# Attention in four large units instead of eight small ones, with the low-part splits on GpSimd

## What was changed

A unit now has the same four key/value heads and two query heads each, but both batch rows: 4 units, 512 columns a head. Each of the four heads has a PSUM bank of its own (`s_all[:, u, :]`) and is computed on its own row tile; one unit fills all four score banks, so the next unit's scores wait for the whole `exps` of this one. `scores` is one step of 8 matmuls, `exps` and `attend` have two halves of two heads each. The values' result and the sums go to two banks (`bank_y`, `bank_d`), used by every unit. The negated maximum and its rest (`neg_max`, `neg_part`) and the normalized y now lie in PSUM; the copy of the block maximum is written as a reduction over one element. POOL does the `split_lo` of all 16 chunks of Wq and Wo and no longer of two context chunks, and none of `y_lo`. N_WARM is 18 instead of 24. The order tables are new.

```diff
-UNITS = tuple((j, pair, b) for j in range(J) for pair in range(G // 2) for b in range(NB))
+UNITS = tuple((j, pair) for j in range(J) for pair in range(G // 2))
-UQ = 2 * P
+UQ = NB * 2 * P
-N_WARM = 24
+N_WARM = 18
...
 POOL_STEPS = (
-    ("inv_std", 0), ("split_lo", 4), ("inv_std", 1), ("split_lo", 6), ("split_lo", 10), ("split_lo", 15),
+    ("inv_std", 0), ("inv_std", 1), ("split_lo", 9), ("split_lo", 10), ("split_lo", 11), ("split_lo", 12),
...
-    bank_y = [nc.alloc_psum_tensor(f"bank_y{i}", [P, 2, UQ], F32) for i in range(2)]
+    bank_y = nc.alloc_psum_tensor("bank_y", [P, UQ], F32)
+    bank_d = nc.alloc_psum_tensor("bank_d", [P, UQ], F32)
+    turned, neg_max, neg_part = bank_d[:, 0:P], bank_d[:, P:P + HD], bank_d[:, P + HD:P + 2 * HD]
...
-            def exps(n):
+            def exps(n, h):
                 act.wait_ge(max_added, n + 1)
                 if n >= 2:
-                    act.wait_ge(pv_done, n - 1)
-                act.activation(pt[n % 2][:, :, :], scores_of(n), ACT.Exp,
+                    act.wait_ge(pv_done, 2 * (n - 2) + h + 1)
+                act.activation(pt[n % 2][:, 2 * h:2 * h + 2, :], s_all[:, 2 * h:2 * h + 2, :], ACT.Exp,
...
-                dve.tensor_copy(block_max[:, :, LO, :], block_max[:, :, HI, :]).then_inc(block_max_ready, 1)
+                if h == 1:
+                    dve.wait_ge(block_max_found, 2 * n + 2)
+                    dve.tensor_reduce(block_max[:, :, LO, :], block_max[:, :, HI, :].unsqueeze(3), AX,
+                                      ALU.max).then_inc(block_max_ready, 1)
...
-                dve.tensor_copy(neg_hi[:, :], neg_max[:, :]).then_inc(neg_hi_ready, 1)
+                dve.tensor_copy(neg_hi[:, :], neg_max).then_inc(neg_hi_ready, 1)
...
-                dve.tensor_tensor(yn[n % 2][:, :], bank_y[n % 2][:, 0, :], inv[:, :], ALU.mult).then_inc(yn_ready, 1)
+                dve.tensor_tensor(bank_y[:, :], bank_y[:, :], inv[:, :], ALU.mult).then_inc(yn_ready, 1)
...
+            def scores(n):
+                j, pair = UNITS[n]
+                pe.wait_ge(q_ready, j * G + 2 * pair + 2)
+                if n == 0:
+                    pe.wait_ge(k_ready, J)
+                    pe.wait_ge(v_ready, NB)
                 else:
-                    pe.wait_ge(qk_half_done, n + 1)
+                    pe.wait_ge(exp_done, 2 * n)
+                for b in range(NB):
+                    for u in range(U4):
+                        rows = slice(u * HD, (u + 1) * HD)
+                        last = pe.matmul(s_all[:, u, b * BQ:(b + 1) * BQ], kt[rows, j, b * P:(b + 1) * P],
...
             def turn_max(n):
                 pe.wait_ge(block_max_ready, n + 1)
+                if n:
+                    pe.wait_ge(total_ready, n)
...
+            def attend(n, h):
+                pe.wait_ge(exp_done, 2 * n + h + 1)
+                if n:
+                    pe.wait_ge(y_ready, n)
```

More of the change, by code:

```diff
@@ L81 @@
[L81 to L85, removed]
+    ("split_hi", 5), ("xt_out", 0, 1), ("split_hi", 6), ("split_hi", 7), ("split_hi", 8), ("split_hi", 9),
@@ new lines @@
+    ("xt_out", 1, 0), ("xt_out", 1, 1), ("split_hi", 10), ("split_hi", 11), ("k_out", 0), ("k_out", 1),
+    ("q_out", 0), ("split_hi", 12), ("q_out", 1), ("split_hi", 13), ("split_hi", 14), ("q_out", 2),
+    ("q_out", 3), ("split_hi", 15), ("exps", 0, 0), ("exps", 0, 1), ("split_hi", 16), ("q_out", 4),
+    ("split_hi", 17), ("split_hi", 18), ("split_hi", 19), ("split_hi", 20), ("split_hi", 21), ("split_hi", 22),
+    ("split_hi", 23), ("q_out", 5), ("exps", 1, 0), ("exps", 1, 1), ("y_out", 0), ("q_out", 6),
@@ L92 @@
[L92 to L96, removed]
@@ L97 @@
-    ("spread_max", 5), ("inverse", 4), ("key_max", 6), ("y_norm", 4), ("y_lo", 3), ("x2_add", 1),
-    ("spread_max", 6), ("inverse", 5), ("key_max", 7), ("y_norm", 5), ("x2_add", 2), ("y_lo", 5),
-    ("spread_max", 7), ("inverse", 6), ("y_norm", 6), ("x2_add", 3), ("y_lo", 6), ("inverse", 7),
[3 rows of a table removed]
-    ("ffn_out", 0, 1), ("x2t_out", 1, 1), ("ffn_out", 1, 0), ("ffn_out", 1, 1), ("ffn_out", 1, 2),
+    ("make_masks",), ("split_lo", 0), ("split_lo", 1), ("x_stats", 0), ("split_lo", 2), ("x_norm", 0),
@@ new lines @@
+    ("split_lo", 3), ("split_lo", 4), ("xt_out", 0, 0), ("split_lo", 5), ("xt_out", 0, 1), ("split_lo", 6),
+    ("x_stats", 1), ("split_lo", 7), ("x_norm", 1), ("split_lo", 8), ("xt_out", 1, 0), ("xt_out", 1, 1),
+    ("v_out", 0), ("v_out", 1), ("make_scale",), ("key_max", 0, 0), ("key_max", 0, 1), ("spread_max", 0),
+    ("key_max", 1, 0), ("totals", 0), ("key_max", 1, 1), ("inverse", 0), ("spread_max", 1), ("y_norm", 0),
+    ("y_lo", 0), ("key_max", 2, 0), ("key_max", 2, 1), ("totals", 1), ("inverse", 1), ("spread_max", 2),
@@ L104 @@
+    ("y_norm", 1), ("y_lo", 1), ("key_max", 3, 0), ("key_max", 3, 1), ("totals", 2), ("x2_add", 0),
+    ("inverse", 2), ("spread_max", 3), ("y_norm", 2), ("x2_add", 1), ("y_lo", 2), ("x2_add", 2), ("totals", 3),
[3 rows of a table added]
+    ("ffn_out", 0, 0), ("x2t_out", 1, 0), ("x2t_out", 1, 1), ("ffn_out", 0, 1), ("ffn_out", 1, 0),
+    ("ffn_out", 1, 1), ("ffn_out", 1, 2),
 )
@@ L112 @@
[L112 to L122, removed]
@@ new lines @@
+    ("q_head", 4, 0, 2), ("add_max", 0), ("q_head", 4, 2, 8), ("attend", 0, 0), ("scores", 1),
+    ("attend", 0, 1), ("q_head", 5, 0, 8), ("q_head", 6, 0, 2), ("turn_max", 1), ("q_head", 6, 2, 8),
+    ("add_max", 1), ("q_head", 7, 0, 6), ("scores", 2), ("q_head", 7, 6, 8), ("attend", 1, 0),
+    ("attend", 1, 1), ("project", 0, 0, 2), ("turn_max", 2), ("add_max", 2), ("scores", 3), ("attend", 2, 0),
+    ("attend", 2, 1), ("project", 0, 2, 4), ("project", 1, 0, 1), ("turn_max", 3), ("project", 1, 1, 4),
@@ L263, in wait_split @@
             engine.wait_ge(raw_lo_dve, i + 1 - sum(c < i for c in LO_BY_POOL))
[L265 to L270, removed]
     def y_part(n, part):
[L273 to L277, removed]
+        j, pair = UNITS[n]
+        return y_s[:, j, 2 * pair:2 * pair + 2, part, :].rearrange("p g (b q) -> p b g q", b=NB)
+    y_sum = bank_y[:, :].rearrange("p (b g q) -> p b g q", b=NB, g=2)
     def split_low(engine, i, done):
@@ L360, in _ @@
                     load_ffn()
-                elif step == "y_lo":
-                    y_low(pool, *i, y_lo_pool)
         @block.scalar
@@ L399, in y_out @@
                 act.wait_ge(yn_ready, n + 1)
[L400 to L401 removed]
+                act.activation(y_part(n, HI), y_sum, ACT.Copy).then_inc(y_hi, 1)
             def scale_ffn():
@@ L596, in _ @@
                 elif step == "y_lo":
-                    y_low(dve, *i, y_lo_dve)
+                    y_lo(*i)
                 elif step == "x2_add":
@@ L758, in ffn, with keep_warm @@
                         last.then_inc(ffn_done, 1)
+            def keep_warm(count):
+                for _ in range(count):
+                    pe.transpose(bank_b[:, 0:P], ident[:, :], ident[:, :])
             pe.wait_ge(const_made, 2)
-            for _ in range(N_WARM):
-                pe.transpose(bank_b[:, 0:P], ident[:, :], ident[:, :])
+            keep_warm(N_WARM)
             for step, *i in PE_STEPS:
```

196 lines of the change are left out of this document (84 added, 112 removed), and 6 rows, old and new, of the table DVE_STEPS.

## What the kernel has to compute

```python
x = x + xattn(layernorm(x), ctx, ctx, Wq, bq, Wk, bk, Wv, bv, Wo, bo)
x = x + ffn(layernorm(x), kernel, scale)
# xattn: 32 query heads of 32 columns, 8 key/value heads (4 query heads share one)
scores = einsum('bhgqd,bhkd->bhgqk', Q, K) / sqrt(32)
y = einsum('bhgqk,bhkd->bhgqd', softmax(scores), V) ; y @ Wo + bo
# ffn: the last 205 of 1024 inputs are multiplied by -4, then x_ei @ kernel, times scale
```

## The kernel as it stood

| What | us |
|---|---|
| Median of 3 runs (131.65 to 132.49) | 132.47 |
| The profiled execution's own time | 132.19 |
| Its span, first to last instruction, core 7 (slowest) | 130.4 |
| PE busy (matmuls) | 113.6 |
| DVE busy | 86.4 |
| ACT busy | 45.3 |
| POOL busy | 36.8 |
| DMA queues' share of the span, q1 and q0 | 41.2% |

### One profiled run, no edit

How to read it: one execution, slowest core, us unless ns; L and a number is a source line. 1 busy time by engine, 2 the same in 40 slices (tenths; PEclk the granted TensorE clock), 3 DMA queues, 4 the chain that set the end, 5 groups by cost and what they waited for, 6 DMA issues and landing times.

```text
span 130.4 us, 1933 instructions; the slowest of 8 cores (127.3 to 130.4 us)
## 1 busy us (share of the span) xinstructions
PE 113.6 (87%) x752; PEld 84.1 (65%) x752; DVE 86.4 (66%) x146; ACT 45.3 (35%) x62; POOL 36.8 (28%) x36
## 2 busy tenths in 40 slices
PE   5938999999999699839997609999999999899992
PEld 5927997999789376825476206375756888545461
DVE  1267679773479848994199997498796757661422
ACT  3124594735245187703914104031554100303000
POOL 6010651440002509946972980002000001010000
PEclk9995599999999999975699995599999999999999
DMA  4999999999854130792000039400000000002222
GB/s 96 191 288 305 328 289 349 329 314 320 292 167 161 39 124 0 200 216 74 0 0 0 5 116 404 123 0 0 0 0 5 0 0 0 0 3 80 85 81 80
DMA packets 5945, 16.51 MB, mean 127 GB/s; under 512 B 560, under 2 KB 1072, under 8 KB 5936
## 3 DMA queue, kind: packets, MB, share of 16 engines
q1 hardware_dynamic: 4896, 14.29, 35.9%
q0 software_dynamic: 1040, 2.10, 5.3%
HBM read 14.29 MB, written 1.05 MB: 118 GB/s over the span
## 4 chain that ended last, share of the span: by engine, by line
PE 60%; DVE 23%; DMA 6%; issue 5%; ACT 3%; SPq 1%
PE s_all L755 10%; PE bank_a L724 9%; PE bank_b L724 9%; PE bank_a L653 7%; DMA raw<-kvx 6%; PE s_all L674 5%; DVE block_max L494 4%; PE bank_y L705 4%; DVE neg_hi L507 3%; DVE mx L514 3%; PE s_all L617 3%; PE bank_b L653 3%; PE bank_y L708 3%; PE s_all L628 3%; DVE neg_part L509 3%
## 5 line engine op out<-in xcount | busy, mean ns | idle before, releaser
L395 ACT ACTIVATE pt<-s_all 128x1024 f32<-128x1024 f32 x8 | 8.2, 1027 | 26.7 <-PE s_all L695 26.7
L281 POOL TENSOR_TENSOR wq_s<-raw,wq_s 128x1024 fp32r<-128x1024 f32 x3 | 7.7, 2567 | 23.3 <-ACT wq_s L372 23.3
L653 PE MATMUL bank_a<-xt,wq_s 128*128 128x256 f32 x96 | 14.1, 297 | 0.0
L755 PE MATMUL s_all<-ffn_s,xnt 128*128 128x512 f16 (+1 forms) x64 | 13.4, 366 | 0.6 <-DVE xnt L559 0.6
L653 PEld LDWEIGHTS bank_a<-xt,wq_s 128*128 128x128 f32 x96 | 12.6, 199 | 1.7 <-issue 1.5
L724 PE MATMUL bank_a<-wo_s,y_s 128*128 128x512 f32 x48 | 13.5, 430 | 0.0
L653 PE MATMUL bank_b<-xt,wq_s 128*128 128x256 f32 x96 | 13.4, 289 | 0.0
L724 PE MATMUL bank_b<-wo_s,y_s 128*128 128x512 f32 x48 | 12.9, 404 | 0.0
L281 POOL TENSOR_TENSOR wo_s<-raw,wo_s 128x1024 fp32r<-128x1024 f32 x5 | 12.9, 2586 | 0.0
L653 PEld LDWEIGHTS bank_b<-xt,wq_s 128*128 128x128 f32 x96 | 12.1, 191 | 1.2 <-ACT q_s L388 0.7
L494 DVE TRANSPOSE_TENSOR_REDUCE block_max<-s_all 128x32 f32<-128x1024 f32 x8 | 9.9, 1234 | 3.1 <-PE s_all L674 3.0
(11 more groups left out here) (75 smaller groups left out, 180.5 us busy)
## 6 DMA issues: line engine op xcount, KB each, us to landing
raw<-wq SPq DMA_DIRECT2D x8, 512.0 KB, 7.7
raw<-wo SPq DMA_DIRECT2D x8, 512.0 KB, 5.4
raw<-kvx SPq DMA_DIRECT2D x7, 384.0 KB, 10.0
ffn_s<-ffn_w POOLq DMA_DIRECT2D x1, 2048.0 KB, 9.4
x_s<-x SPq DMA_DIRECT2D x2, 512.0 KB, 8.4
out<-x_s SPq DMA_DIRECT2D x3, 256.0 KB, 2.3
bo_s<-bo SPq DMA_DIRECT2D x1, 512.0 KB, 7.4
raw<-kvx SPq DMA_DIRECT2D x1, 256.0 KB, 2.9
```

Source lines behind the costliest of these rows:

```text
L281: engine.tensor_tensor(raw_part(i, LO), raw_whole(i), raw_part(i, HI).bitcast(F32), ALU.subtract).then_inc(done, 1)
L395: act.activation(pt[n % 2][:, :, :], scores_of(n), ACT.Exp, scale=SOFTMAX_SCALE).then_inc(exp_done, 1)
L653: last = pe.matmul(q_bank[m % 2][:, 0:TOK], wq_s[m % WQN][:, w_part, k, :], xt[:, k, x_part, :], start=k == 0 and (w_part, x_part) == TERM ...
L755: last = pe.matmul(ffn_bank[b][i][:, 0:c1 - c0], xnt[b][:, part, k, :], ffn_s[:, k, c0:c1], start=k == 0 and part == HI, stop=k == KC - 1 ...
```

## Timing with the edit

Change in run time: -10.7%.

In four runs of each, the changed kernel took 117.7 to 127.94 us and the kernel before 131.25 to 132.49; in the two near 127 two cores of one die had a granted clock of 0.81 to 0.84, and every ratio here and below leaves such runs out. The ratio is **0.893 [0.884, 0.903]**. The profiled execution took 118.1 us, 116.3 of them span; the prediction's sum gave 118.5 for it and 118.6 for the median.

A forecast was written before the change was run, and what follows sets the result against it. PE's own work bounds 60% of the span, most of the rest being held DVE instructions. Work -7.2, opening +1.7, waits -3.5, clock -3.0, end -0.7, gaps -1.0 sum to -13.7 from 132.19; forecast 118.6 us, range 113 to 127.

The forecast's parts named there:

- R3: Rival, chance 0.06: any SBUF operand gets a DVE operation held by POOL's splits, 28 us over three units; 141 us.
- R4: Rival, chance 0.06: add and scores run tile after tile and each unit's chain is uncovered; about 130 us.
- R1: Rival, chance 0.13: no lower clock, and DVE goes before POOL in the opening; 113.5 us.
- R2: Rival, chance 0.15: the reduction replacing the copy is still held, 1.2 to 2.2 us in each of three units; 126 us.
- The spread's wait: Around unit 2, between turn and add: PE waits 2.2 us for DVE's spread, behind unit 1's sums and inverse.
- the exponentials': Between unit 2's add and unit 3's scores: PE waits 2.1 us for two exponentials.
- the 0.4 for y_out: Around unit 2: PE waits another 0.4 us for y_out and y_lo of unit 1.
- the wait behind the last attend: After the last attend, PE waits 1.5 us for DVE's sums, inverse and y beyond its projection work.
- The 0.3 for ACT's seven Wo splits: ACT does seven Wo splits before the q_out that frees bank_b, so PE waits 0.3 us for the bank.
- three terms for waits, the end and short gaps: Savings booked for PE: 3.5 us from waits, 0.7 at the end, 1.0 from fewer short issue gaps.
- The 0.4 us ahead of the second q_head: In the opening, the second Wq block's split ends at 30.9, PE is there at 30.5: 0.4 us later.
- this order of POOL and DVE: In the opening, POOL's Wq split was taken to precede the norm, +1.7 us; with DVE first, about 0.

## Looking back

### Why the prediction was right, and where it was not

**Right in total**, and its mechanism holds in the main: the small copies, roundings and two-input operations in SBUF are held while POOL works on SBUF, those that read PSUM are not, and with the operands moved the two holes of the earlier trace rows go. As a rule for every DVE operation with all its tensors in SBUF it was too wide: the reduction (219 to 221 ns) and the transposition (445 to 447 ns) have all of theirs there and were never held. R3 (held by any operand in SBUF) fell on the rounding's 192 ns and the spread's 691, R4 (tile after tile) on 1.08 and 0.44 us. Neither half of R1 came: the clock fell once, and POOL went first in the opening. R2 fell on 221 ns as the reduction's maximum. The Trainium skill ("SBUF — State Buffer", section "Who interferes with whom") locks out neither a reduction nor, outside the two-port modes, an operation with at most one SBUF input; the trace agrees on both.

**By its steps.** PE's work of a unit: scores 1.08 against 1.05, add 0.44 against 0.43, attend as before. The spread's wait 1.91 against 2.2, the exponentials' 2.13 against 2.1, the 0.4 for y_out none; the wait behind the last attend 1.4 against 1.5. The 0.3 for ACT's seven Wo splits did not come: q_out ended at 53.5, PE wanted the bank at 54.9. From the first q_head to the end of the span, before and after:

```profile
26.33:130.40 104.07, 91.58 (x617) 63.07 (x615) 70.31 (x122) 32.15 (x45) 28.15 (x16) 0.93 0.29 90
```

```profile
28.67:116.30 87.63, 79.76 (x596) 58.63 (x596) 45.56 (x82) 31.82 (x43) 42.27 (x20) 0.96 0.35 102
```

PE is idle 12.5 us of the first and 7.9 of the second, -4.6, where the prediction's three terms for waits, the end and short gaps add up to -5.2. PE's busy time falls by 11.8. The kernel before with only its operands in PSUM has the same matmuls in that stretch, at a clock of 1.00:

```profile
25.85:116.10 90.25, 85.66 (x617) 60.26 (x615) 60.96 (x122) 32.13 (x45) 30.14 (x16) 1.00 0.33 104
```

So the lower clock had cost the kernel before 5.9; after, scores and attend at the low clock are 1.0 and 1.5 longer, 2.5 in all. As an estimate from these numbers, the clock gave 3.4 (3.0 booked) and the work 8.4 (7.2 booked). The larger work, the smaller gain in waits and the later opening nearly cancel: that the sum came within 0.4 us of the span's -14.1 is in part luck.

Reading PSUM cost next to nothing: at equal shapes the rounding took 192 ns against 182 unheld in SBUF, the rest 256 against 252, the spread 691 against 691 (the second figures from the run with the small operands in SBUF). By the estimate from the Trainium skill ("VectorE: DVE Perf Modes", TRN2 errata) it would have been 65 ns each; the trace disagrees, and the measurement decides.

**The opening was undersized.** The first q_head started at 28.67, 2.3 us later than before and not 1.3. The norm itself was right (2.93 of 3.1 us), but the root ahead of it took 1.20 instead of 0.55 us, when it fell beside a DVE split with two inputs in SBUF, and the first whole context chunk landed at 10.56 instead of 9.47; the landing differs from core to core and kernel to kernel by as much (8.7 to 10.6). The 0.4 us ahead of the second q_head did not come. The prediction had named this order of POOL and DVE as a choice; it is worth 0.5 us in the medians.

**The low clock behind unit 2 was oversized:** 3.4 us were booked for it, the runs with transposes say 1.2 to 2.3 at the end of the kernel. The granted clock was 0.68 over the 6 us behind the wait, not near 0.5 over 7.

**The step that failed is the booking of the gain by parts.** The sum gave the larger units -7.2 us of PE's work as if that were theirs, and the operand places no term of their own. PE's busy time did fall by about that (7.0 us in all between these two), but nearly all of it came back as idle time that the rest of the change brings: all four score banks belong to one unit, so the next scores wait for all its exponentials; nothing was put between its turn and its add; the low clock follows; and the opening has POOL's split in front of the norm. Part of this is the order tables and not the size of the units, which the prediction ("PE has nothing") did not see: with the spread ahead of the inverse on DVE and half a projection behind the turn, the wait for the spread went from 1.9 to 0.2 us. Against the kernel before with only its operands moved, the rest of the change is worth 1 us in the order it had, and without the places it costs 2.8. The terms were worked out along one path, from before to after, where the others were in place; they are no prices of the parts.

**R2's price was too small as well.** It bounded a held copy by one POOL instruction, 1.2 to 2.2 us. The copy back in its place was held for 11.43 us, over five. The copy of 2409 ns that bounded it stood at 41.66 us beside a single POOL split of 2.38 us, behind which POOL was idle for over 4. The spread of 3.59 us, held from 74.50 to 78.08, could have warned: when it started, the split of the earlier trace rows had not begun, and POOL was issuing a DMA.

```profile
74.37 1.05 POOL L350 DMA_DIRECT2D ffn_s<-ffn_w  x1
```

So that hold already passed the boundary between two POOL instructions. The price of a hold is at most the length of POOL's row without a gap, and the change lengthens these rows.

### What to carry to other kernels

Where GpSimd works on SBUF for long, give each small VectorE operation on the critical chain an input in PSUM, or write a copy as a reduction: here that alone took 10% off, and the larger tiles paid only with it. (No run has an operation that only writes PSUM.) Price the parts of a change in both orders, alone and last, before booking a gain to one of them. In a wait of PE of some 2 us that was not closed, 16 transposes kept the clock and were worth 1 to 2 us. And a long GpSimd operation should not be let start right ahead of the one VectorE operation that everybody waits for; here that was worth 0.5 us.

### What the hardware showed that was not expected

A held SBUF copy on DVE can wait through several GpSimd instructions that follow without a gap: 11.43 us over five, 4.89 over what was left of three, though another got in at the first boundary, after 0.89. GpSimd's own tiny reciprocal root was held in turn beside a DVE split (1.20 against 0.55 us). And 16 score matmuls on four row tiles take 1.08 to 1.10 us whether neighbours in the queue change the tile or not.
